# A later turn for the gate in the stream of a graph transformer layer

**Profile.** One profiled execution on the slowest core, in us unless ns is written; L12 is line 12 of the kernel. 1 busy time (PEld: TensorE's weight loads), 2 busy tenths in 40 slices (PEclk: granted clock), 3 DMA queues, 4 the chain that ended last, 5 costly groups with the idle time before them and its releaser, 6 DMA issues. The chain is left out here.

```text
span 3298.3 us, 58104 instructions
## 1 busy us (share of the span) xinstructions
PE 2759.9 (84%) x20776; PEld 2173.9 (66%) x20777; DVE 2123.3 (64%) x4965; ACT 1306.1 (40%) x2792; POOL 1921.3 (58%) x1127
## 2 busy tenths in 40 slices
PE   6780499999999999999998979999999883099960
PEld 5660388888888875666655568888888663066650
DVE  7449465555555556567676788989995656365642
ACT  3570144444444433333444334555553332054430
POOL 1413067777887778788777578788881101622216
PEclk9995699999999999999999989999999875599985
DMA  8550535444455454344555555445442512333315
GB/s 215 181 164 1 149 49 74 72 68 68 67 76 73 57 72 61 49 66 60 78 112 119 109 91 71 64 64 69 64 66 52 110 38 74 102 105 94 93 46 153
DMA packets 443045, 280.07 MB, mean 85 GB/s; under 512 B 240656, under 2 KB 421072, under 8 KB 441632
## 3 DMA queue, kind: packets, MB, share of 16 engines
q0 software_dynamic: 310656, 119.36, 27.7%
q1 hardware_dynamic: 90696, 104.45, 11.2%
q10 hardware_dynamic: 41355, 52.00, 5.5%
HBM read 211.64 MB, written 66.28 MB: 84 GB/s over the span
## 5 line engine op out<-in xcount | busy, mean ns | idle before, releaser
L1057 POOL DMA_INDIRECT gacc<-gather_table,gidx x696 | 1454.1, 2089 | 396.7 <-issue 290.2
L1448 DVE TENSOR_TENSOR arena<-arena 128x896 bf16<-128x896 bf16 (+1 forms) x540 | 517.3, 1002 | 63.7 <-PE bank L2068 56.3
L1226 DVE SCALAR_TENSOR_TENSOR arena<-bank,acc 125x256 bf16<-125x256 f32 x400 | 169.6, 424 | 358.9 <-PE bank L1940 358.9
L1661 ACT ACTIVATE arena<-bank,arena 125x256 f32<-125x256 f32 x400 | 189.3, 473 | 501.4 <-DVE arena L1226 442.5
L2068 PE MATMUL bank<-arena 128*128 128x100 bf16 x1890 | 329.1, 212 | 30.7 <-DVE arena L1448 28.4
L1956 PE MATMUL bank<-xa,arena 125*128 125x257 f16 x2400 | 330.0, 273 | 3.1 <-DVE arena L1231 2.6
L1945 PE MATMUL bank<-arena,xt 128*125 128x256 f16 x2400 | 328.6, 273 | 0.0
L1945 PEld LDWEIGHTS bank<-arena,xt 128*125 128x125 f16 x2400 | 285.4, 138 | 31.7 <-issue 0.4
L2030 PE MATMUL bank<-arena 128*125 128x257 bf16 x2400 | 296.4, 279 | 8.1 <-DVE arena L1280 5.5
L2012 PE MATMUL bank<-xt,arena 128*128 128x500 f16 (+1 forms) x1248 | 299.0, 377 | 2.4 <-DMA arena<-mix_query_weights 2.4
L2081 PE MATMUL bank<-xa,arena 125*128 125x260 bf16 x1500 | 290.7, 276 | 0.0
(11 more groups left out here) (377 smaller groups left out, 5143.5 us busy)
## 6 DMA issues: line engine op xcount, KB each, us to landing
xt<-in_L_ffn_w_dram SPq DMA_DIRECT2D x16, 1024.0 KB, 9.6
gacc<-gather_table,gidx POOLq DMA_INDIRECT x696, 6.3
gacc<-gather_table SPq DMA_DIRECT2D x20, 507.8 KB
expert_out<-gacc SPq DMA_DIRECT2D x16, 500.0 KB
expert_rows<-gacc SPq DMA_DIRECT2D x8, 896.0 KB
arena<-expert_rows SPq DMA_DIRECT2D x16, 448.0 KB
xa<-gather_table ACTq DMA_DIRECT2D x10, 634.8 KB
table_terms<-xa ACTq DMA_DIRECT2D x20, 317.4 KB
```

The source lines that it names most:

```text
L1057: pool.indirect_dma_start(out=gacc[:, k, j, :], out_offset=None, in_=table, in_offset=bass.IndirectOffsetOnAxis(ap=gidx[k][:, BLK * b + j: ...
L1448: v.tensor_tensor(onehot, iota_h[0:QN * SL, None, 0:width].broadcast_to([QN * SL, GRP, width]), key[:, :, None].broadcast_to([QN * SL, GRP ...
L1661: a.activation(ex[j % 4], bank[j % 2][0:P, 0:D], ACT.Exp, bias=nk[j % 4]).then_inc(s("k_exp"), 1)
```

**Old kernel.**

- time, median of 3 runs: 3298.16 us (3295.09 to 3301.91)
- the profiled execution: 3299.9 us
- its span: 3298.3 us
- TensorE matmul busy: 2759.9 us (84%)
- VectorE busy: 2123.3 us (64%)
- ScalarE busy: 1306.1 us (40%)
- GpSimd busy: 1921.3 us (58%)
- mean granted clock of TensorE: 0.914
- the 31 steps: end at about 2760 us of the span

**Reference program.**

```python
xn = _layernorm(x, axis=-1)
x = x + _L0_gnn_ref(xn, ...) + _L0_mix_ref(xn[None], ...)[0]
x = x + _L0_ffn_ref(_layernorm(x, axis=-1)[None], ...)[0]

# end of the mix
out1 = _layernorm(inputs + attn_out, g1, beta1)
h = jax.nn.relu(out1 @ W1 + bias1)
ffn_out = h @ W2 + bias2
return _layernorm(out1 + ffn_out, g2, beta2)

# start of the routed part
logits = x @ gate_w + gate_b
probs = jax.nn.softmax(logits, axis=-1)
idx = jnp.argmax(probs, axis=-1)
```

**Patch.**

`TURN_AT` moves: pairs 0 to 9 one step later, pair 10 from step 25 to 26; pairs 11 to 24 stay. With `FIN_AT` unchanged, the first turn of each of the first three parts comes two steps after its sums are started (14, 19, 24) and not one. On TensorE the first turn of a step moves from the head of the step to behind ffn1; its gate product moves from before ffn2 to behind it, and further pairs of the same step follow one by one behind ffn2. On ScalarE the copies `xf_t` move from the head of the step to behind the relu and the square roots, ahead of the second norm.

```diff
--- before.py
+++ after.py
@@ -52,7 +52,7 @@
 NORM_GROUPS = (0, 5, 10, 15, 20, 23, 25)
 LN_AT = [8, 9, 10, 11, 12, 13, 14, 15, 16, 17, 18, 19, 20, 21, 22, 23, 24, 24, 25, 25, 26, 26, 27, 28, 28]
 FIN_AT = (14, 19, 24, 27, 28, 29)
-TURN_AT = [15, 16, 17, 18, 19, 20, 21, 22, 23, 24, 25, 25, 26, 26, 27, 28, 28, 28, 28, 28, 29, 29, 29, 30, 30]
+TURN_AT = [16, 17, 18, 19, 20, 21, 22, 23, 24, 25, 26, 26, 26, 26, 27, 28, 28, 28, 28, 28, 29, 29, 29, 30, 30]
 STEPS = 31
 LAST_NORM = 7
 AT_KEYS, AT_TERMS = 44, 62
@@ -1894,9 +1894,6 @@
                 part_of = [k for k, (lo, hi) in enumerate(parts) for _ in range(lo, hi, 2)]
                 a.wait_ge(s("const_cols"), 3)
                 for step in range(STEPS):
-                    turns = [g for g in range(GROUPS) if TURN_AT[g] == step]
-                    if turns:
-                        xf_t(turns[0])
                     if step < GROUPS:
                         out1_t(step)
                     if 0 <= step - 1 < GROUPS:
@@ -1904,8 +1901,9 @@
                     for k, (lo, hi) in enumerate(parts):
                         if step == hi // 2 + 2:
                             root(1 + k, lo, hi)
-                    for g in turns[1:]:
-                        xf_t(g)
+                    for g in range(GROUPS):
+                        if TURN_AT[g] == step:
+                            xf_t(g)
                     for g in range(GROUPS):
                         if LN_AT[g] == step:
                             a.wait_ge(s("nmr_ready"), 2 + part_of[g])
@@ -2157,24 +2155,18 @@
 
                 for step in range(STEPS):
                     turns = [g for g in range(GROUPS) if TURN_AT[g] == step]
-                    if turns:
-                        turn_xf(turns[0])
                     if step < GROUPS:
                         turn_out1(step)
                     if 0 <= step - 1 < GROUPS:
                         ffn1(step - 1)
-                    if turns and step - 2 < GROUPS:
-                        gate_logits(turns[0])
-                        if turns[1:]:
-                            turn_xf(turns[1])
+                    if turns:
+                        turn_xf(turns[0])
                     if 0 <= step - 2 < GROUPS:
                         ffn2(step - 2)
-                        if turns[1:]:
-                            gate_logits(turns[1])
-                    elif turns:
-                        for g in turns[1:]:
-                            turn_xf(g)
-                            gate_logits(g - 1)
+                    for g in turns[1:]:
+                        gate_logits(g - 1)
+                        turn_xf(g)
+                    if turns:
                         gate_logits(turns[-1])
 
                 pe.wait_ge(s("onehot_ready"), 1)
```

**Estimate beforehand.** It took the exchange between TensorE and VectorE to bound the kernel, with no engine full. Savings of 16, 9 and 2 us gave 27 us, less 1 us for new waits, hence 3272 us, range 3262 to 3288.

**After the run.** Change in run time: -0.68%.

The changed kernel takes 3275.77 us (median of 12 runs, 3268.01 to 3290.25), the kernel before 3295.82 us in its 12 runs (3288.93 to 3307.66). The ratio is 0.9932, 95% interval 0.9917 to 0.9947: 20 us, or 0.7%, faster.

The account below looks back on a forecast made before the run.

Parts of the forecast that it names:

- the busier engine and no longer the exchange between TensorE and VectorE: Two stretches between parts one, two and three: the busier engine sets the rhythm, 31 to 32 us each, saving 16 us.
- The stretch between the third and fourth parts: After part three's sums: VectorE becomes the limit at 27 to 28 us, down from 36.9, saving 9 us.
- The tail: The 25.3 us after the fourth part's sums, TensorE busy at half clock: stays or loses a little, 2 us.
- 1 us for new waits: ScalarE's copy of a turned pair now stands behind the square root that waits for VectorE: 1 us taken off.
- The strongest way to a slower kernel: Square root holds copy, gate and second product (12 us); step 26's four turns delay part four: about 3308 us; slower 0.04.

**Why the prediction came out in its range, with one term wrong.**

The main cause of the gain is the distance. TensorE works through its program in order, and the first turn of each of the first three parts (the transposition of finished rows for the gate) stood one step behind the start of that part's graph sums on VectorE, so TensorE idled 6.35, 7.27 and 7.18 us before it while feed-forward products that did not need the sums queued behind the turn. With the turn one step later and nothing else of the change (the old place in the step, the old order of calls in the last steps), those waits were 2.42, 1.35 and 1.68 us and the kernel took 3271.69 us against 3296.97: ratio 0.9936 (0.9918 to 0.9955), which is 21 us. With only the place in the step moved, the waits were still 5.03, 4.33 and 4.62 us and the ratio was 1.0000 (0.9978 to 1.0022). The full change took 3275.77 against 3295.82 us, 0.9932 (0.9917 to 0.9947).

The points below go by stretches of the stream in one profiled execution each; a stretch runs from the end of one part's graph sums on VectorE to the end of the next part's.

- **With the waits gone, the busier engine and no longer the exchange between TensorE and VectorE sets the time of parts two and three: right.** I gave 31 to 32 us for each of the two stretches between parts one, two and three; they took 33.24 and 29.83 us, against 39.95 and 38.69, so 15.6 us came of the 16 forecast. The second is five steps of TensorE at full clock with almost no idle time (29.06 of 29.8 us busy).
- **The stretch between the third and fourth parts: right in what limits it, too small in size.** I said that VectorE would limit it at 27 to 28 us, down from 36.9, with 23.0 us of work; it took 23.9 us with VectorE busy for 22.8, so VectorE stood idle for about 1 us of the 4 to 5 that I had allowed. The saving there, 12.9 us between the two profiled executions, is partly luck of the clock: with nothing changed but the order of calls in the steps behind it, the same code took 30.2 us at a mean granted clock of 0.73, where the profile before had 36.8 at 0.50. Against 30.2 us the saving is 6.3.
- **The tail, behind the fourth part's sums, keeps its length or gains 2 us: wrong, and the step that failed.** The stretch after the fourth part's sums grew from 25.31 to 34.79 us. The diff also swaps two calls in the late steps: the gate product of a pair now comes ahead of the next pair's turn, where the turn used to come first and ran while ScalarE copied the last one. Each product waits 0.68 us for its copy, and a pair takes 3.45 us in place of 2.41; over ten pairs that is 10 us. Putting the old order back in the late steps alone brought the stretch to 25.3 us and the kernel to 3268.47 us (ratio 0.9928, 0.9900 to 0.9957, an interval that overlaps with that of the whole change); making only this swap in the kernel before cost 10 us (3306.97 us, ratio 1.0034, 1.0013 to 1.0055). I had read the loop as the same turns and products in another place and did not read their order.
- **1 us for new waits, as ScalarE's copy of a turned pair now stands behind the square root: right in kind.** Behind the square root, which waited 2.66 us for VectorE, ScalarE copied a turned pair late, and TensorE waited 1.23 us for it once in the first stretch. The granted clock, 1.00 up to there, then fell to half: the next pair's first product took 3.55 us, not 1.85, and the mean was 0.58 over 8.2 us. With the old order of the last steps put back the same 1.23 us wait occurred and the clock fell too, but was back after one product (3.34 us), and the whole stretch took 31.7 us at a mean clock of 0.95 instead of 33.2 at 0.90. What such a wait costs beyond its own length varies between executions.
- **The strongest way to a slower kernel** was that ScalarE's copy, held by the square root, would cost two steps of 6 us, and four pairs turned in step 26 as much as the waits. It did not come. The copy was held once, for the 1.23 us above. In step 26 TensorE waited 0.68 us for each of four copies, in a stretch that VectorE limits, and with these four turns as they are and only the old order of the last steps put back, that stretch took 23.9 us and the tail 25.3.

The forecast was a gain of 26 us (16 and 9 for the three stretches, 2 for the tail, 1 taken off); 20 were measured. The stretches of the two profiled executions give 19.0: 3.5 us more than forecast in the first three, 11.5 us less in the tail. That 3272 lies so near the measured 3275.8 is in part luck. A gain that was put too low in one stretch, and that owes a part to the clock, covered some of a loss that was not seen in another, and the kernel before measured 2.3 us less than the 3298.16 from which the forecast started.

The Trainium skill, page "Perfetto Trace Analysis", section "Optimizing Tensor Performance" (Matmuls), says that independent groups of matmuls should rotate through PSUM banks so that the evacuation of one overlaps the matmuls of the next. The trace of the kernel before agrees. Here the order of the calls decided as well: the late steps rotate over five banks in both orders, and only the order with the next turn ahead of the product hides the copy (2.41 against 3.45 us a pair).

**What to carry to other kernels.**

An engine that runs its program in order stops everything behind a wait, so put an instruction that needs another engine's long result as many steps behind the start of that result as it takes, and count the independent work between them: waits of 6.35 to 7.27 us fell to 1.35 to 2.42 us with one more step of 4.7 us in between, and to 0.80 us or less with the head of the next step as well. Moving the turn within the step by 2.2 us alone left waits of 4.33 to 5.03 us, each with half clock behind it, and no gain in the time that could be measured. When a diff moves calls, compare the order of calls on each engine in every branch, the last steps too: two swapped lines took back a third of the gain (9.5 of 28.5 us).

**What the runs showed of the hardware.**

TensorE's granted clock stayed at 0.50 (1.2 GHz of 2.4) throughout the stretch behind the fourth part's graph sums, although TensorE was busy for 25.2 of 25.3 us with the turns and the 8-column gate products, in the kernel before and in the changed kernel with the old order of its last steps alike. The stretch from part two to part three of the kernel after, whose steps hold the feed-forward products, ran at 1.00 over 29.8 us.

The clock in one stretch is not a property of the code alone: the stretch from part three to four took 36.8 us at 0.50 in one kernel and 30.2 us at 0.73 in another that has the same code up to there, both behind a wait of 7.18 us. In the second the clock stood at 1.00 for 13.0 us of it (2702.6 to 2715.6), and at 0.56 and 0.51 in the parts before and behind. The Trainium skill, page "TensorE: Matmul & The Clock Gate", section "What's actually happening", gives two levels, 1.2 and 2.4 GHz. The trace agrees: the first feed-forward product of a pair takes 1.85 us at one level and 3.55 us at the other, and the mean of 0.73 is a mix of the two in time.
